# Two of the first layer's four full chunks computed in two rounded parts, in a recommendation tower kernel

## The chip, the cores and the metric

The kernel runs on one core of one Trainium2 chip. The metric is the device time of one execution in microseconds (us). It has five engines that run side by side and meet through semaphores: TensorE (PE, with its weight loads as PEld), VectorE (DVE), ScalarE (ACT), GpSimd (POOL) and SyncE (SP), which here only starts transfers.

## What is computed

For 1024 samples, 32 embedding rows of 32 numbers are gathered, one from each table. Two layers of a compressed interaction network follow, then a small dense tower:

```
e      = stack(tbl_f[ids[:, f]])              # b, 32 fields, 32 dims
z      = einsum('bhd,bmd->bhmd', e, prev)     # prev = e, then layer 1
cur    = relu(einsum('bpd,pn->bnd', z.reshape(b, h*m, d), W))   # n = 128
result = sum over d of concat(layer 1, layer 2)                 # b, 256
y      = (relu(relu(concat(result, ctx) @ W1 + b1) @ W2 + b2)) @ w3
```

All of it is float32.

## The kernel before, in words

The batch is cut in 8 blocks of 128 samples. A tile is 4 of the 32 dimensions for one block, so 64 tiles of 512 columns (4 x 128), and each tile has 4 slots, one for each dimension: 256 slots, numbered g, with t = g // 4 the tile and dd = g % 4.

**First layer.** It is symmetric in its two fields, so only the products of fields h and h + s with s from 0 to 16 are formed, against weights that hold both orders added. They lie in four full chunks of 128 rows (z1, n = 0 to 3) and a half chunk (n = 4). The transposed embeddings (x_t) are written to DRAM twice, one under the other, and read back in six replicated and shifted forms (x_rep, `replicate`, L186 to L203); ScalarE puts the first in PSUM (`place_r`, L285), VectorE multiplies it by the other five (`z1_chunk`, L389). TensorE multiplies the four full chunks in plain fp32 (`l1_full`, L495). The half chunk goes in two rounded parts (fp32r): ScalarE rounds (`half_high`, L291), VectorE subtracts (`half_low`, L394), one matmul with three stacked copies of 32 rows adds high x low, high x high and low x high (`l1_half`, L499). The result goes through relu to p_hi (ScalarE, `relu1`, L297) and p_lo (VectorE, `p_low`, L399), and into a sum over dimensions (`sum1`, L408/L411).

**Second layer.** For each slot there are 8 banks. A bank's product is three fp32r matmuls (`product`, L505 to L507: p_hi x w1_lo, p_hi x w1_hi, p_lo x w1_hi) with 512 columns, 4 fields by 128 outputs. Four banks go to ScalarE, which scales each 128-column part by one embedding column (`scale_bank`, L305), after which GpSimd folds the 16 parts to 2 with three additions (`fold_products`, L216, L219, L224). The other four go to VectorE, which multiplies and adds part by part (`multiply_add`, L427), taking the two folded parts as the start of its two chains. Each side has a ring of three PSUM banks.

**The order.** It is written out by hand. TensorE's loop over the slots g does, for c = 0 to 3, the ScalarE product of slot g + 2, then the VectorE product of slot g. In between: in dd == 0, behind c = 0 and c = 1, the full chunks 2 and 3 of tile t + 1, behind c = 2 its half chunk; in dd == 1 behind c = 2 the transposition for tile t + 3 (`turn_x`, L488, which waits for sum1); in dd == 3, behind c = 2 and c = 3, chunks 0 and 1 of tile t + 2. ScalarE's loop follows with relu1, take_x, place_r and half_high between its banks, VectorE's with p_low and sum1 in dd == 1, the five z1 chunks in dd == 2, and half_low in dd == 3. GpSimd does fold_products(g) and then starts one gather of a later block (L209), two for each of the first 16 slots; at the end of a block two small additions (L230, L233). fold(g) is what the text calls its three additions for slot g.

Of the kernel before, what the change touches and what calls it, by code (L numbers as in the profile page):

```python
# [5 lines left out]
F32 = mybir.dt.float32  # L6
F32R = mybir.dt.float32r
I32 = mybir.dt.int32
U32 = mybir.dt.uint32
ALU = mybir.AluOpType  # L10
ACT = mybir.ActivationFunctionType

P = 128
# [3 lines left out]
N1 = 128  # L17
N2 = 128
BLOCKS = BATCH // P
D_TILE = 4  # L20
COLS = D_TILE * P
T_BLOCK = DIM // D_TILE
TILES = BLOCKS * T_BLOCK
# [11 lines left out]
S_CHUNK = P // FIELDS  # L35
SHIFTS = FIELDS // 2 // S_CHUNK
HALF = FIELDS // 2
Z1_OPS = SHIFTS + 1

TOP1 = 512  # L40
# [3 lines left out]
L1_BANK, T_BANK = 0, 1  # L44
# [4 lines left out]
def build_dlrm(nc, ctx_t, ids, tables, w_top1, b_top1, w_top2, b_top2, w_top3, filt0, filt0_t, filt1, ident, out):  # L49
    es = ExitStack()  # L50
    with es:
        def sb(name, shape, dt):
            return es.enter_context(nc.sbuf_tensor(name, shape, dt))

        def sem(name):
            return es.enter_context(nc.semaphore(name))
# [8 lines left out]
        x_t = sb("x_t", [P, 2, P], F32)  # L65
        x_rep = sb("x_rep", [P, 2, SHIFTS + 2, COLS], F32)
        z1 = sb("z1", [P, SHIFTS + 1, COLS], F32)
        half_hl = sb("half_hl", [3 * 32, COLS], F32R)
        w0_in = sb("w0_in", [P, 2, SHIFTS + 1, N1], F32)
        w0_lhh = sb("w0_lhh", [3 * 32, N1], F32R)  # L70
# [48 lines left out]
        rep_in = [sem("rep_in_even"), sem("rep_in_odd")]  # L119
        z1_ready = sem("z1_ready")  # L120
        r_ready = sem("r_ready")
        half_hi = sem("half_hi")
        half_lo = sem("half_lo")
        w0_ready = sem("w0_ready")
        w0_hi_ready = sem("w0_hi_ready")
# [80 lines left out]
        @block.gpsimd  # L206
        def _(pool):
            def gather(k, f):
                nc.gpsimd.indirect_dma_start(  # L209
                    emb[:, k % 3, f, :], None, tables[f],  # L210
                    bass.IndirectOffsetOnAxis(ids_sb[:, k, f:f + 1].bitcast(U32), 0)).then_inc(gathered[k % 3], 16)

            def fold_products(g):
                s = g % 3
                pool.wait_ge(a_taken, A_BANKS * (g + 1))
                nc.gpsimd.tensor_tensor(scaled[:, s, 0:8, :], scaled[:, s, 0:8, :], scaled[:, s, 8:16, :],  # L216
                                        ALU.add).then_inc(halved, 1)
                pool.wait_ge(halved, 2 * g + 1)
                nc.gpsimd.tensor_tensor(scaled[:, s, 0:4, :], scaled[:, s, 0:4, :], scaled[:, s, 4:8, :],  # L219
                                        ALU.add).then_inc(halved, 1)  # L220
                pool.wait_ge(halved, 2 * g + 2)
                if g >= 3:
                    pool.wait_ge(mac, MACS * (g - 3) + 2)
                nc.gpsimd.tensor_tensor(fold[:, s, :, :], scaled[:, s, 0:2, :], scaled[:, s, 2:4, :],  # L224
                                        ALU.add).then_inc(folded, 1)

            def fold_sum1(k):
                wide = sum1_wide[:, k % 2, :]
                pool.wait_ge(sum1_done, T_BLOCK * (k + 1))
                nc.gpsimd.tensor_tensor(wide[:, 0:2 * P], wide[:, 0:2 * P], wide[:, 2 * P:4 * P],  # L230
                                        ALU.add).then_inc(sum1_folded, 1)
                pool.wait_ge(sum1_folded, 2 * k + 1)
                nc.gpsimd.tensor_tensor(sums[:, 0, k * P:(k + 1) * P], wide[:, 0:P], wide[:, P:2 * P],  # L233
                                        ALU.add).then_inc(sum1_folded, 1)

            pool.wait_ge(ids_in, 16)
            for f in range(FIELDS):
                gather(0, f)
            for g in range(SLOTS):
                fold_products(g)  # L240

                if g < BLOCK_SLOTS // 2:
                    for f in (2 * g, 2 * g + 1):
                        gather(1, f)
                else:
                    k = (g - BLOCK_SLOTS // 2) // BLOCK_SLOTS + 2
                    f = (g - BLOCK_SLOTS // 2) % BLOCK_SLOTS
                    if k < BLOCKS:
                        if f == 0 and k >= 3:
                            pool.wait_ge(mac, MACS * BLOCK_SLOTS * (k - 2))  # L250
                        gather(k, f)
                if g % BLOCK_SLOTS == BLOCK_SLOTS - 1:
                    fold_sum1(g // BLOCK_SLOTS)

        @block.scalar
        def _(act):
            act.wait_ge(w1_loaded, 16)
            nc.scalar.activation(w1_hi[:].rearrange("p c n -> p (c n)"), w1_raw, ACT.Copy).then_inc(w1_hi_ready, 1)
            act.wait_ge(w0_ready, 1)
            nc.scalar.activation(w0_lhh[:], w0_in[0:96, 0, SHIFTS, :], ACT.Copy).then_inc(w0_hi_ready, 1)  # L260
            act.wait_ge(ctx_loaded, 16 * 6)
            nc.scalar.activation(ctx_hhl[:], ctx_in[:], ACT.Copy).then_inc(ctx_hi, 1)
            nc.scalar.activation(wc_lhh[:], wc_in[:], ACT.Copy).then_inc(ctx_hi, 1)
# [14 lines left out]
            def place_r(t):  # L278
                act.wait_ge(rep_in[t % 2], 16 * REPS * (t // 2 + 1))
                act.wait_ge(x_taken, min(max(t + 2, 3), TILES))  # L280
                if t >= 1:
                    act.wait_ge(sum1_done, t)
                if t >= T_BLOCK + 2:
                    act.wait_ge(s2_taken, block_of(t - 2))
                nc.scalar.activation(ps[:, L1_BANK, :], x_rep[:, t % 2, 0, :], ACT.Copy).then_inc(r_ready, 1)  # L285

            def half_high(t):
                act.wait_ge(z1_ready, Z1_OPS * (t + 1))
                if t >= 1:
                    act.wait_ge(l1_done, t)  # L290
                nc.scalar.activation(half_hl[:], z1[0:96, SHIFTS, :], ACT.Copy).then_inc(half_hi, 1)  # L291
# [23 lines left out]
            for t in range(3):  # L315
                take_x(t)
            place_r(0)
            half_high(0)
            relu1(0)
            for g in range(A_LEAD):  # L320
                for c in range(A_BANKS):
                    scale_bank(g, c)
                if g == 0:
                    place_r(1)
                    half_high(1)
            for g in range(SLOTS):
                t, dd = g // D_TILE, g % D_TILE
                for c in range(A_BANKS):
                    if dd == 0 and c == 3 and t + 1 < TILES:
                        relu1(t + 1)  # L330
                    if g + A_LEAD < SLOTS:
                        scale_bank(g + A_LEAD, c)
                    if dd == 1 and c == 2:
                        if t + 3 < TILES:
                            take_x(t + 3)
                        if t % T_BLOCK == 0 and t:
                            take_sum2(block_of(t) - 1)
                    if dd == 1 and c == 3 and t + 2 < TILES:
                        place_r(t + 2)
                    if dd == 2 and c == 3 and t + 2 < TILES:  # L340
                        half_high(t + 2)
                if dd == 3 and t % T_BLOCK == T_BLOCK - 4 and t + 4 < TILES:
                    order_by_dim(block_of(t + 4))
# [19 lines left out]
        def _(dve):  # L363
# [2 lines left out]
            dve.wait_ge(w0_loaded, 32)  # L366
            w0_sum = w0_in[:, 0, :, :]
            nc.vector.tensor_tensor(w0_sum, w0_sum, w0_in[:, 1, :, :], ALU.add).then_inc(w0_ready, 1)
            dve.wait_ge(w0_hi_ready, 1)
            nc.vector.tensor_tensor(w0_lhh[0:32, :], w0_sum[0:32, SHIFTS, :], w0_lhh[0:32, :].bitcast(F32),  # L370
                                    ALU.subtract).then_inc(w0_lo_ready, 1)
            dve.wait_ge(w1_hi_ready, 1)
# [105 lines left out]
        def _(pe):  # L478
# [9 lines left out]
                nc.tensor.transpose(xt_ps, emb_df[:, k % 2, d:d + D_TILE, :].rearrange("p d f -> p (d f)"),  # L488
                                    eye[:]).then_inc(x_turned, 1)

            def l1_full(t, n):
                if n == 0:
                    pe.wait_ge(w0_ready, 1)
                    pe.wait_ge(z1_ready, Z1_OPS * (t + 1))
                nc.tensor.matmul(ps[:, L1_BANK, :], w0_in[:, 0, n, :], z1[:, n, :], start=(n == 0), stop=False)  # L495

            def l1_half(t):
                pe.wait_ge(half_lo, t + 1)
# [30 lines left out]
            pe.wait_ge(eye_in, 16)  # L529
            for t in range(3):  # L530
                turn_x(t)
            for n in range(SHIFTS):
                l1_full(0, n)
            pe.wait_ge(w0_lo_ready, 1)
            l1_half(0)
            pe.wait_ge(w1_lo_ready, 1)
            for g in range(A_LEAD):
                for c in range(A_BANKS):
                    for_act(g, c)
            l1_full(1, 0)  # L540
            l1_full(1, 1)
            for g in range(SLOTS):
                t, dd = g // D_TILE, g % D_TILE
                for c in range(A_BANKS):
                    if g + A_LEAD < SLOTS:
                        for_act(g + A_LEAD, c)
                    for_dve(g, c)

                    if dd == 0 and t + 1 < TILES:
                        if c < 2:  # L550
                            l1_full(t + 1, 2 + c)
                        elif c == 2:
                            l1_half(t + 1)
                    if dd == 1 and c == 2:
                        if t + 3 < TILES:
                            turn_x(t + 3)
                        if t % T_BLOCK == 0 and t:
                            turn_sum2(block_of(t) - 1)
                    if dd == 3 and c >= 2 and t + 2 < TILES:
                        l1_full(t + 2, c - 2)  # L560
            turn_sum2(BLOCKS - 1)

            pe.wait_ge(small_in, 16 * 5)
# [63 lines left out]
```

## Time and profile before

| | us |
|---|---|
| median of 3 runs | 1876.88 (1875.71 to 1877.93) |
| the profiled execution | 1877.48 |
| its span | 1875.7 |
| PE busy | 1736.5 (93%) |
| PE weight loads busy | 1268.9 (68%) |
| DVE busy | 1535.6 (82%) |
| ACT busy | 1285.4 (69%) |
| POOL busy | 1399.2 (75%) |

Busy time of TensorE is the union of matmuls whose recorded ends overlap, so it says less than the distance from one start to the next. Starts and lengths in a timeline are in us from the start of the span. In brackets behind a row stands how long its engine was idle before it and what ended that.

### The profile page before, as it was taken

The numbers are of one execution on the slowest core, as the hardware profiler recorded it, in microseconds if no ns is written. First come the engines' busy times: TensorE is split into PE (matmuls) and PEld (weight loads), VectorE is DVE, ScalarE is ACT, GpSimd is POOL, SyncE is SP. The second block draws the span as 40 slices with busy tenths as digits, with TensorE's granted clock in tenths as the row PEclk, the third lists the DMA queues.
The fourth block names the chain that finished last, engine by engine and source line by source line (L and its number), as shares of the span: only waits on it lengthen the run. The fifth ranks groups of instructions, "written<-read, shape, count | busy, mean of one in ns | idle before, by whom it ended". The sixth has DMA issues, their size and how long they took to land.

```text
span 1875.7 us, 27920 instructions
## 1 busy us (share of the span) xinstructions
PE 1736.5 (93%) x6872; PEld 1268.9 (68%) x6872; DVE 1535.6 (82%) x5127; ACT 1285.4 (69%) x4387; POOL 1399.2 (75%) x1044
## 2 busy tenths in 40 slices
PE   0389999999999999999999999999999999999998
PEld 0167777777777777777777777777777777777773
DVE  1169888888988898898888888888988898888881
ACT  1167777777777777677777777777777777777772
POOL 7079978777887887787788778877877876666670
PEclk9989999999999999999999999999999999999999
DMA  3222122122212221221221122222221211111100
GB/s 103 72 70 63 59 70 65 58 65 70 57 61 68 67 61 60 70 60 61 66 71 54 61 70 67 59 62 71 60 60 66 70 55 58 68 60 59 60 1 0
DMA packets 85190, 115.19 MB, mean 61 GB/s; under 512 B 16065, under 2 KB 37185, under 8 KB 84898
## 3 DMA queue, kind: packets, MB, share of 16 engines
q1 hardware_dynamic: 76834, 109.20, 16.7%
q0 software_dynamic: 8192, 4.21, 2.9%
q8 instruction: 54, 0.88, 0.2%
q14 instruction: 110, 0.90, 0.1%
HBM read 104.96 MB, written 8.39 MB: 60 GB/s over the span
## 4 chain that ended last, share of the span: by engine, by line
PE 81%; DVE 10%; issue 3%; POOL 2%; DMA 1%; SPq 1%; ACT 0%; DVEq 0%; POOLq 0%
PE ps L505 23%; PE ps L507 22%; PE ps L506 21%; PE ps L495 12%; DVE acc L427 7%; POOL emb L209 2%; DVE sum_wide L411 2%; PE ps L488 1%; PE ps L499 1%; DMA x_rep<-x_by_field 1%; PE ps L579 1%; DVE sum_rows L446 1%; SPq L196 1%; DMA x_by_field<-x_t 0%; SPq L186 0%
## 5 line engine op out<-in xcount | busy, mean ns | idle before, releaser
L305 ACT ACTIVATE scaled<-ps,emb 128x128 f32<-128x128 f32 x4096 | 1144.2, 373 | 289.3 <-PE ps L507 285.5
L427 DVE SCALAR_TENSOR_TENSOR acc<-ps,emb,acc 128x128 f32<-128x128 f32 x3328 | 954.9, 345 | 173.1 <-PE ps L507 170.5
L505 PE MATMUL ps<-w_lo,p_hi 128*128 128x512 f32 x2048 | 923.2, 451 | 10.5 <-ACT scaled L305 7.1
L216 POOL TENSOR_TENSOR scaled<-scaled 128x1024 f32<-128x1024 f32 x256 | 614.6, 2401 | 343.5 <-ACT scaled L305 342.4
L507 PE MATMUL ps<-w_hi,p_lo 128*128 128x512 f32 x2048 | 802.2, 392 | 0.0
L506 PE MATMUL ps<-w_hi,p_hi 128*128 128x512 f32 x2048 | 801.7, 391 | 0.0
L505 PEld LDWEIGHTS ps<-w_lo,p_hi 128*128 128x128 f32 x2048 | 386.8, 189 | 195.0 <-issue 62.5
L506 PEld LDWEIGHTS ps<-w_hi,p_hi 128*128 128x128 f32 x2048 | 385.6, 188 | 123.5 <-issue 60.5
L507 PEld LDWEIGHTS ps<-w_hi,p_lo 128*128 128x128 f32 x2048 | 384.6, 188 | 84.6
L219 POOL TENSOR_TENSOR scaled<-scaled 128x512 f32<-128x512 f32 x256 | 331.4, 1295 | 20.1
L209 POOL DMA_INDIRECT emb<-table,ids_sb x256 | 254.3, 993 | 48.7 <-issue 19.2
L495 PE MATMUL ps<-z,w_in 128*128 128x512 f32 x512 | 265.6, 602 | 26.1 <-DVE z L389 26.1
L389 DVE TENSOR_TENSOR z<-ps,x_rep 128x512 f32<-128x512 f32 (+1 forms) x320 | 217.7, 682 | 60.3 <-ACT ps L285 60.3
L224 POOL TENSOR_TENSOR fold<-scaled 128x256 f32<-128x256 f32 x256 | 189.5, 740 | 20.1
L427 DVE SCALAR_TENSOR_TENSOR acc<-ps,emb,fold 128x128 f32<-128x128 f32 x512 | 155.3, 345 | 43.8 <-PE ps L507 39.8
L291 ACT ACTIVATE half_hl<-z 96x512 fp32r<-96x512 f32 x64 | 40.5, 633 | 151.2 <-DVE z L389 151.2
L495 PEld LDWEIGHTS ps<-z,w_in 128*128 128x128 f32 x512 | 98.3, 192 | 51.6 <-issue 30.5
L488 PE MATMUL ps<-eye,emb_df 128*128 128x128 f32 x64 | 19.7, 308 | 93.9 <-ACT emb_df L269 50.5
L427 DVE SCALAR_TENSOR_TENSOR ps<-ps,emb,acc 128x128 f32<-128x128 f32 x256 | 89.6, 350 | 0.0
L488 PEld LDWEIGHTS ps<-eye,emb_df 128*128 128x128 f32 x64 | 9.0, 141 | 118.4 <-issue 117.1
L433 DVE TENSOR_TENSOR ps<-ps,acc 128x128 f32<-128x128 f32 x256 | 74.0, 289 | 0.0
L446 DVE SCALAR_TENSOR_TENSOR sum_rows<-ps,sum_rows 128x128 f32<-128x128 f32 x248 | 70.0, 282 | 0.0
(45 smaller groups left out, 391.3 us busy)
## 6 DMA issues: line engine op xcount, KB each, us to landing
x_rep<-x_by_field SPq DMA_DIRECT2D x320, 256.0 KB
x_rep<-x_by_field SPq DMA_DIRECT2D x64, 192.0 KB
x_by_field<-x_t SPq DMA_DIRECT2D x512, 16.0 KB
emb<-table,ids_sb POOLq DMA_INDIRECT x256, 4.9
scaled<-filt SPq DMA_DIRECT2D x1, 2048.0 KB, 10.0
t_w<-w_top SPq DMA_DIRECT2D x2, 512.0 KB, 10.2
w_in<-filt SPq DMA_DIRECT2D x1, 320.0 KB, 3.3
w_in<-filt_t SPq DMA_DIRECT2D x1, 320.0 KB, 3.6
```

The lines of the kernel that those rows point to most:

```text
L209: nc.gpsimd.indirect_dma_start(emb[:, k % 3, f, :], None, tables[f], bass.IndirectOffsetOnAxis(ids_sb[:, k, f:f + 1].bitcast(U32), 0)).the ...
L216: nc.gpsimd.tensor_tensor(scaled[:, s, 0:8, :], scaled[:, s, 0:8, :], scaled[:, s, 8:16, :], ALU.add).then_inc(halved, 1)
L219: nc.gpsimd.tensor_tensor(scaled[:, s, 0:4, :], scaled[:, s, 0:4, :], scaled[:, s, 4:8, :], ALU.add).then_inc(halved, 1)
L224: nc.gpsimd.tensor_tensor(fold[:, s, :, :], scaled[:, s, 0:2, :], scaled[:, s, 2:4, :], ALU.add).then_inc(folded, 1)
L305: one = nc.scalar.activation(scaled[:, g % 3, H_BANK * c + j, :], ps[:, A_AT + n % A_RING, j * N2:(j + 1) * N2], ACT.Copy, scale=field_sca ...
L389: nc.vector.tensor_tensor(z1[rows, n, :], ps[rows, L1_BANK, :], x_rep[rows, t % 2, 1 + n, :], ALU.mult).then_inc(z1_ready, 1)
L427: nc.vector.scalar_tensor_tensor(to, ps[:, D_AT + n % D_RING, j * N2:(j + 1) * N2], field_scalar(g, H_BANK * (A_BANKS + c) + j), before, A ...
L446: nc.vector.scalar_tensor_tensor(rows, chains_end(g), 0.0, rows, ALU.max, ALU.add).then_inc(summed, 1)
L495: nc.tensor.matmul(ps[:, L1_BANK, :], w0_in[:, 0, n, :], z1[:, n, :], start=(n == 0), stop=False)
L505: nc.tensor.matmul(to, p_hi[:, t % 2, cols], w1_lo[:, c, :], start=True, stop=False)
L506: nc.tensor.matmul(to, p_hi[:, t % 2, cols], w1_hi[:, c, :], start=False, stop=False)
L507: return nc.tensor.matmul(to, p_lo[:, t % 2, cols], w1_hi[:, c, :], start=False, stop=True)
```

## The change

Two of the four full chunks, n = 0 and 1, are no longer multiplied in fp32. ScalarE rounds both to fp32r in one operation (`z1_high`), GpSimd subtracts to get the low part in one operation (`z1_low`), and TensorE does three fp32r matmuls for each: low weights x high, high weights x high, high weights x low. The weights are rounded and split once at the start, by ScalarE and VectorE. The order of the chunks becomes 2, 3, 0, 1, so that the two fp32 chunks stand in dd == 3 and the two split ones in dd == 0.

```diff
+L1_ORDER = (2, 3, 0, 1)
+Z1_SPLIT = 2
...
+            def z1_low(t):
+                pool.wait_ge(z1_hi_ready, t + 1)
+                nc.gpsimd.tensor_tensor(z1_lo[:], z1[:, 0:Z1_SPLIT, :], z1_hi[:].bitcast(F32),
+                                        ALU.subtract).then_inc(z1_lo_ready, 1)
...
             for f in range(FIELDS):
                 gather(0, f)
+            z1_low(0)
             for g in range(SLOTS):
                 fold_products(g)
+                if g == 0:
+                    z1_low(1)
+
+                if g % D_TILE == 3 and g // D_TILE + 2 < TILES:
+                    z1_low(g // D_TILE + 2)
...
+            nc.scalar.activation(w0_hi[:], w0_in[:, 0, 0:Z1_SPLIT, :], ACT.Copy).then_inc(w0_hi_ready, 1)
...
+            def z1_high(t):
+                act.wait_ge(z1_ready, Z1_OPS * t + Z1_SPLIT)
+                if t >= 1:
+                    act.wait_ge(l1_done, t)
+                nc.scalar.activation(z1_hi[:], z1[:, 0:Z1_SPLIT, :], ACT.Copy).then_inc(z1_hi_ready, 1)
...
             place_r(0)
+            z1_high(0)
             half_high(0)
...
                     place_r(1)
+                    z1_high(1)
                     half_high(1)
...
+                    if dd == 2 and c == 2 and t + 2 < TILES:
+                        z1_high(t + 2)
                     if dd == 2 and c == 3 and t + 2 < TILES:
                         half_high(t + 2)
...
+            nc.vector.tensor_tensor(w0_lo[:], w0_sum[:, 0:Z1_SPLIT, :], w0_hi[:].bitcast(F32),
+                                    ALU.subtract).then_inc(w0_lo_ready, 1)
...
-            def l1_full(t, n):
-                if n == 0:
+            def l1_chunk(t, n):
+
+                if n == Z1_SPLIT:
                     pe.wait_ge(w0_ready, 1)
                     pe.wait_ge(z1_ready, Z1_OPS * (t + 1))
-                nc.tensor.matmul(ps[:, L1_BANK, :], w0_in[:, 0, n, :], z1[:, n, :], start=(n == 0), stop=False)
+                if n >= Z1_SPLIT:
+                    nc.tensor.matmul(ps[:, L1_BANK, :], w0_in[:, 0, n, :], z1[:, n, :], start=(n == Z1_SPLIT), stop=False)
+                else:
+                    pe.wait_ge(z1_lo_ready, t + 1)
+                    nc.tensor.matmul(ps[:, L1_BANK, :], w0_lo[:, n, :], z1_hi[:, n, :], start=False, stop=False)
+                    nc.tensor.matmul(ps[:, L1_BANK, :], w0_hi[:, n, :], z1_hi[:, n, :], start=False, stop=False)
+                    nc.tensor.matmul(ps[:, L1_BANK, :], w0_hi[:, n, :], z1_lo[:, n, :], start=False, stop=False)
...
                     if dd == 0 and t + 1 < TILES:
                         if c < 2:
-                            l1_full(t + 1, 2 + c)
+                            l1_chunk(t + 1, L1_ORDER[2 + c])
...
                     if dd == 3 and c >= 2 and t + 2 < TILES:
-                        l1_full(t + 2, c - 2)
+                        l1_chunk(t + 2, L1_ORDER[c - 2])
```

## Rows read from the trace of the kernel before

**Rows 1.** The page: busy time of each engine, and the chain that ended last.
```profile
PE 1736.5 (93%) x6872; PEld 1268.9 (68%) x6872; DVE 1535.6 (82%) x5127; ACT 1285.4 (69%) x4387; POOL 1399.2 (75%) x1044
...
PE 81%; DVE 10%; issue 3%; POOL 2%; DMA 1%; SPq 1%; ACT 0%; DVEq 0%; POOLq 0%
```

**Rows 2.** The chain in order of time, mid-run: start, how far it advances, what.
```profile
1005.64 0.86 PE ps L495 x2
1006.50 0.23 PE ps L505
```

**Rows 3.** Timeline of TensorE over one tile: start, length, line.
```profile
1000.98 1.02 PE L495 MATMUL ps<-z,w_in 128*128 128x512 f32 x2
...
1016.51 0.30 PE L488 MATMUL ps<-eye,emb_df 128*128 128x128 f32 x1 [0.70 <-DVE sum_wide L411]
...
1027.26 0.50 PE L505 MATMUL ps<-w_lo,p_hi 128*128 128x512 f32 x1
...
1028.06 1.02 PE L495 MATMUL ps<-z,w_in 128*128 128x512 f32 x2
```

**Rows 4.** Timeline of VectorE over the same tile: where its four slots begin.
```profile
1005.67 0.61 DVE L427 SCALAR_TENSOR_TENSOR acc<-ps,emb,fold 128x128 f32<-128x128 f32 x2
...
1007.91 1.13 DVE L427 SCALAR_TENSOR_TENSOR acc<-ps,emb,acc 128x128 f32<-128x128 f32 x4 [0.72 <-PE ps L507]
...
1013.13 0.61 DVE L427 SCALAR_TENSOR_TENSOR acc<-ps,emb,fold 128x128 f32<-128x128 f32 x2 [0.23 <-PE ps L507]
...
1019.60 0.61 DVE L427 SCALAR_TENSOR_TENSOR acc<-ps,emb,fold 128x128 f32<-128x128 f32 x2 [0.22 <-PE ps L507]
...
1021.63 0.68 DVE L389 TENSOR_TENSOR z<-ps,x_rep 128x512 f32<-128x512 f32 x1
...
1027.12 0.59 DVE L427 SCALAR_TENSOR_TENSOR acc<-ps,emb,fold 128x128 f32<-128x128 f32 x2
```

**Rows 5.** ScalarE: its timeline in dd == 2, and two groups by line.
```profile
1021.64 1.14 ACT L305 ACTIVATE scaled<-ps,emb 128x128 f32<-128x128 f32 x4 [0.22 <-PE ps L507]
...
1026.46 0.63 ACT L291 ACTIVATE half_hl<-z 96x512 fp32r<-96x512 f32 x1 [2.32 <-DVE z L389]
...
L262 ACT ACTIVATE ctx_hhl<-ctx_in 96x1024 fp32r<-96x1024 f32 x1 | 1.0, 1039 | 0.0
...
L269 ACT ACTIVATE emb_df<-emb 128x1024 f32<-128x1024 f32 x8 | 17.1, 2140 | 30.3 <-DMA emb<-table,ids_sb 30.3
```

**Rows 6.** GpSimd: one group by line, and its timeline in the same tile.
```profile
L216 POOL TENSOR_TENSOR scaled<-scaled 128x1024 f32<-128x1024 f32 x256 | 614.6, 2401 | 343.5 <-ACT scaled L305 342.4
...
1023.50 0.96 POOL L209 DMA_INDIRECT emb<-table,ids_sb  x1
...
1028.34 0.73 POOL L224 TENSOR_TENSOR fold<-scaled 128x256 f32<-128x256 f32 x1
...
1031.24 2.38 POOL L216 TENSOR_TENSOR scaled<-scaled 128x1024 f32<-128x1024 f32 x1 [1.07 <-ACT scaled L305]
```

**Rows 7.** Timeline of the start and first block, ScalarE, GpSimd and VectorE.
```profile
94.96 0.60 ACT L285 ACTIVATE ps<-x_rep 128x512 f32<-128x512 f32 x1 [2.64 <-DMA x_rep<-x_by_field]
...
113.46 2.41 POOL L216 TENSOR_TENSOR scaled<-scaled 128x1024 f32<-128x1024 f32 x1 [3.11 <-ACT scaled L305]
...
202.66 0.61 DVE L427 SCALAR_TENSOR_TENSOR acc<-ps,emb,fold 128x128 f32<-128x128 f32 x2 [0.58 <-POOL fold L224]
...
211.89 2.39 POOL L216 TENSOR_TENSOR scaled<-scaled 128x1024 f32<-128x1024 f32 x1
...
221.77 0.73 POOL L224 TENSOR_TENSOR fold<-scaled 128x256 f32<-128x256 f32 x1
...
224.04 0.61 DVE L427 SCALAR_TENSOR_TENSOR acc<-ps,emb,fold 128x128 f32<-128x128 f32 x2 [0.25 <-PE ps L507]
```

**Rows 8.** Timeline of VectorE: half_low in the first block and mid-run.
```profile
212.24 2.61 DVE L394 TENSOR_TENSOR half_hl<-z,half_hl 32x512 fp32r<-32x512 f32 x1
...
1029.17 0.76 DVE L394 TENSOR_TENSOR half_hl<-z,half_hl 32x512 fp32r<-32x512 f32 x1
```

More of the change, by code:

```diff
@@ L67, in build_dlrm @@
         z1 = sb("z1", [P, SHIFTS + 1, COLS], F32)
+        z1_hi = sb("z1_hi", [P, Z1_SPLIT, COLS], F32R)
+        z1_lo = sb("z1_lo", [P, Z1_SPLIT, COLS], F32R)
+        w0_hi = sb("w0_hi", [P, Z1_SPLIT, N1], F32R)
+        w0_lo = sb("w0_lo", [P, Z1_SPLIT, N1], F32R)
         half_hl = sb("half_hl", [3 * 32, COLS], F32R)
@@ L121, in build_dlrm @@
         r_ready = sem("r_ready")
+        z1_hi_ready = sem("z1_hi_ready")
+        z1_lo_ready = sem("z1_lo_ready")
         half_hi = sem("half_hi")
@@ L368, in _ @@
             nc.vector.tensor_tensor(w0_sum, w0_sum, w0_in[:, 1, :, :], ALU.add).then_inc(w0_ready, 1)
-            dve.wait_ge(w0_hi_ready, 1)
+            dve.wait_ge(w0_hi_ready, 2)
+            nc.vector.tensor_tensor(w0_lo[:], w0_sum[:, 0:Z1_SPLIT, :], w0_hi[:].bitcast(F32),
+                                    ALU.subtract).then_inc(w0_lo_ready, 1)
             nc.vector.tensor_tensor(w0_lhh[0:32, :], w0_sum[0:32, SHIFTS, :], w0_lhh[0:32, :].bitcast(F32),
@@ L531, in _ @@
                 turn_x(t)
-            for n in range(SHIFTS):
-                l1_full(0, n)
-            pe.wait_ge(w0_lo_ready, 1)
+            pe.wait_ge(w0_lo_ready, 2)
+            for n in L1_ORDER:
+                l1_chunk(0, n)
             l1_half(0)
@@ L539, in _ @@
                     for_act(g, c)
-            l1_full(1, 0)
-            l1_full(1, 1)
+            l1_chunk(1, L1_ORDER[0])
+            l1_chunk(1, L1_ORDER[1])
             for g in range(SLOTS):
```

## The prediction

> **What bounds the kernel now.** I read the page first: TensorE is busy 93% of the span and carries 81% of the chain that ended last, VectorE 10% [rows 1]. Then the chain in order of time: in the middle of the run it is a row of matmuls in which a product matmul of the second layer advances it by 0.23 us and a full-precision first-layer chunk (L495, two records) by 0.86 us [rows 2]. A tile repeats every 27.08 us, and the first layer is the only fp32 work in it [rows 3].
>
> TensorE is not alone. Twice per tile it waits for VectorE: turn_x waits 0.70 us for sum1, and in the dd == 3 slot the third VectorE product starts only at 1027.26, just after VectorE has ended the dd == 2 slot and begun the next at 1027.12 [rows 3, 4]. I write each slot's number as dd = g mod 4. But both of these waits hang on TensorE again: VectorE begins dd == 1 at 1013.13 and dd == 2 at 1019.60 directly behind a TensorE matmul, with a wait of 0.22 or 0.23 us, and from there to turn_x or to 1027.26 it is only its own work [rows 4]. So the loop closes through TensorE, and what is cut from TensorE in the dd == 0 slot moves the whole tile, as long as VectorE has room there. It has: it begins dd == 0 at 1005.67 and then waits 0.72 us at the second bank, and again at the third and fourth [rows 4].
>
> **Part 1, three one-pass matmuls for two of the four fp32 chunks.** The split chunks (n = 0, 1) stand in dd == 0, behind c = 0 and c = 1. Each falls from 0.86 us to three matmuls of the products' kind and shape (fp32r, 128x512), 3 x 0.23 = 0.69 [rows 2]. That is 0.17 a chunk, 0.34 us a tile. The bounds are an fp32 chunk's own step (0.43 a record, two in 0.86: three of that would be 1.29, a loss of 0.43 a chunk) and the product's. The product's row is nearest by far, the same type, shape and count of three, so 0.34; by the rounding of its rows 0.30 to 0.38. The other two chunks only change places with these; they stay fp32 and cost what they did. The weight halves (w0_hi on ScalarE, w0_lo on VectorE, one 128x256 operation each) are made while those engines wait for gathers: nothing.
>
> **Part 2, z1_high on ScalarE, 64 times 128x1024.** The nearest row is the 96x1024 rounding at 1.04 us; the other end is the 128x1024 copy with a permuted read, 2.14 [rows 5]. I take 1.04, since partitions run side by side and the read here is plain. Its place is after the third bank of dd == 2: that bank is done at 1021.64 + 1.14 = 1022.78, VectorE's second z1 chunk at 1021.63 + 0.68 = 1022.31 [rows 4, 5]. So it runs from 1022.7 to 1023.75, and the fourth bank behind it ends at about 1024.9 in place of 1024.1. The next instruction, half_high, sits idle 2.32 us until 1026.46 for VectorE's last chunk [rows 5], which covers the 1.04 (or the 2.14). TensorE next needs that fourth bank's buffer for the third ScalarE product of dd == 3, one product ahead of 1027.26: covered. Without the cover each microsecond would be one per tile. Cost: nothing.
>
> **Part 3, z1_low on GpSimd, 64 times 128x1024.** The same shape costs 2.40 us in fold_products [rows 6]. The output type is new there; on VectorE half_low, with an fp32r output of 32x512, takes 0.76 against 0.68 of a plain z1 chunk [rows 4, 8]. I take 2.41 and keep 1.9 and 4.8 (twice) as ends. It stands behind fold(dd == 3) and ahead of the gather that now starts at 1023.50, and waits for z1_high at 1023.75. What is queued behind it: that gather, then fold(dd == 0). z1_low runs 1023.85 to 1026.26, the gather starts at 1026.4, 2.9 us late. fold(dd == 0) now ends at 1028.34 + 0.73 = 1029.07 and will end at 1032.0; VectorE wants it at 1005.67 + 27.08 = 1032.75 [rows 4, 6]. The fold after that waits 1.07 us for ScalarE today, so it slips 2.9 - 1.1 = 1.8, from about 1035.8 (a fold is 4.6 to 4.8 us, part 4) to 1037.6, and is wanted at 1013.13 + 27.08 - 0.34 = 1039.9: 2.2 us left, 1.9 if a collision on VectorE (below) costs GpSimd 0.33. Then GpSimd waits for ScalarE again and is level. Cost in a steady tile: nothing. SyncE's queue gets no transfer and no wait; the gather's move is harmless, since it serves a later block. TensorE wants z1_lo at about 1032.5: covered by 6 us.
>
> **Part 4, the first 16 slots.** Here GpSimd has two gathers a slot. fold(2) starts at 113.46 and fold(16) at 211.89: 14 slots of 7.03 us, 28.1 a tile against TensorE's 27.08. From fold(2) at 113.46 on it never waits until past fold(17), which ends at 221.77 + 0.73 = 222.50; it has once already held VectorE up, by 0.58 us at 202.66 [rows 7]. Four z1_low (tiles 2 to 5) fall in that run: 4 x (2.41 + 0.08) = 9.96. The run starts 0.34 earlier, so fold(17) ends at 222.50 - 0.34 + 9.96 = 232.12. VectorE began that slot at 224.04, and this is a dd == 1 slot, without room. So the run stands 8.1 us later there, and TensorE's savings in iterations 0 to 4 are inside this. fold(16) is late too, but VectorE has its dd == 0 waits to take that up; fold(14), with three z1_low ahead of it, is 7.1 late, which the 8.1 contain. From slot 16 on there is one gather: 211.89 to 222.50 hold two folds and one gather of 0.96, so a fold is under 4.8 and a slot 5.8. A tile is then 4 x 5.8 + 2.5 = 25.7 us against 26.74, so GpSimd recovers. At the very start z1_high(0), z1_low(0) and the quicker first tile count nothing: the next step, place_r(1), waits 2.64 us for a transfer until 94.96 anyway [rows 7].
>
> **Sum.** Iterations 5 to 62 keep their saving: 58 x 0.34 = 19.7 us. Less 8.1 makes 11.6. The profiled execution took 1877.48 us (span 1875.7), so 1865.9; the median of the three runs shown is 0.6 below it, so 1865.3. With 0.30 to 0.38 a tile and 7 to 10 us lost at the start: 1862 to 1869.
>
> **A port on the way.** half_low, VectorE's only repeated operation with both inputs in SBUF, takes 0.76 us at 1029.17, but 2.61 at 212.24, where fold's first addition had begun at 211.89: it ended 0.56 us after that addition did [rows 8, 7]. In the changed kernel that addition runs from 1027.4 to 1029.8, so half_low should end near 1030.35 in place of 1029.93, 0.4 later. TensorE needs the bank behind it for a product at 1028.06 + 2 x 0.86 + 3 x 0.69 = 1031.85, and VectorE is done with it at 1029.93 + two steps of 0.3 = 1030.5, so some 1.2 us are free with the weight load's lead. The Trainium skill, "SBUF — State Buffer", Who interferes with whom, says that a VectorE instruction with two SBUF inputs and a GpSimd instruction that reads SBUF exclude each other for a whole instruction; the 2.61 us row agrees. By that rule the meeting depends on the start alone, which is rival C.
>
> **The rivals.**
> A. The first block hides its extra GpSimd work, and 63 tiles save 0.34: 21.4 us, 1855.5. For it: only one wait for GpSimd of 0.58 us today. Against it: the run without a wait [rows 7]. 0.11.
> B. GpSimd becomes the bound in every tile: z1_low ends later than I say. The point is 2.0 us later; beyond 1.9 each microsecond is paid 58 times. At 4.8 us for z1_low: 0.5 x 58 = 29, and 4 x 2.4 = 9.6 in the first block: 1904. For it: no GpSimd row writes fp32r; against it: the same shape is the steadiest row there. 0.05.
> C. The port: if fold's addition starts within the last microsecond before half_low, VectorE loses up to 1.85 us a tile. With z1_high at 2.14 it starts at 1028.5 and half_low ends at 1031.4, 0.3 past the free 1.2: 0.3 x 58 = 17, so 1883. Against it: it takes a z1_high twice as long. 0.04.
> D. The saving in dd == 0 turns into a VectorE wait and only the first block's 8.1 stays: 1885. Against it: VectorE waits there today. 0.04.
> E. The first block costs twice as much (the late folds also shift transfers or the clock): 16 us, 1873. 0.08, on the edge of what can be told.
> That the split isn't made at all can't be: the matmuls are written out.
>
> **Chances.** A measurement of this kernel can tell about 0.2%, 3.75 us, from no change. The forecast has 0.68, A 0.11, E 0.08 (half of it faster), so faster 0.83, same 0.04, and B, C, D slower 0.13. The range takes in the forecast, A and E, 1855 to 1874, and leaves out 0.13.
>
> **What would show it.** Right: a tile of 26.7 us in the middle; 1.73 us for two fp32 chunks in dd == 3 but 0.69 for each split one; half_high ends where it did, with an idle of about 1.3 before it; z1_low at 2.4 with a short wait for ScalarE; waits of VectorE for fold in slots 4 to 17 only, adding to some 8 us; slot 17 beginning near 232. Wrong: a tile of 27.1 (D), waits for fold or z1_low in every tile (B), half_low near 2 us throughout (C), slot 17 near 223 (A) or beyond 238 (E).

## The result, and the profile after

The changed kernel took 1866.1 us, the median of 4 runs (1865.85 to 1866.6), against 1877.41 for the kernel before on the same chip: a ratio of 0.9942, with a 95% interval of 0.9928 to 0.9955. The forecast was 1865.3. The profiled execution took 1866.05 us, its span 1864.2, 11.5 us less than before. That the total is so near is partly luck: the experiments below show one gain and two losses that the sum did not have, and two errors of the working cancel in the first block.

The page of the changed kernel, busy time, chain by engine, and groups by line (busy us, mean ns, idle before). L237 is `z1_low`, L311 `z1_high`, L426 `half_low`:

```profile
PE 1715.2 (92%) x7000; PEld 1294.0 (69%) x7000; DVE 1560.7 (84%) x5128; ACT 1339.7 (72%) x4452; POOL 1565.9 (84%) x1108
...
PE 73%; DVE 14%; POOL 6%; issue 4%; DMA 1%; SPq 1%; ACT 1%; DVEq 0%; POOLq 0%
...
L237 POOL TENSOR_TENSOR z_lo<-z,z_hi 128x1024 fp32r<-128x1024 f32 x64 | 153.6, 2400 | 60.4 <-ACT z_hi L311 60.4
...
L426 DVE TENSOR_TENSOR half_hl<-z,half_hl 32x512 fp32r<-32x512 f32 x64 | 82.6, 1290 | 3.3 <-ACT half_hl L317 1.4
...
L311 ACT ACTIVATE z_hi<-z 128x1024 fp32r<-128x1024 f32 x64 | 68.8, 1076 | 2.8 <-DVE z L421 2.7
```

GpSimd has gone from 75% to 84% and stands in the chain with 6% in place of 2 [rows 1]. Both new operations cost nearly what the nearest rows said: 2.40 us for 2.40, and 1.08 for 1.04.

TensorE's timeline mid-run, one split chunk behind a product, and the fp32 chunk behind c = 3 of dd == 3 in two tiles running:

```profile
1003.47 1.02 PE L529 MATMUL ps<-z,w_in 128*128 128x512 f32 x2
...
1005.72 0.39 PE L532 MATMUL ps<-z_hi,w_lo 128*128 128x512 f32 x1
1005.95 0.40 PE L533 MATMUL ps<-z_hi,w_hi 128*128 128x512 f32 x1
1006.18 0.39 PE L534 MATMUL ps<-z_lo,w_hi 128*128 128x512 f32 x1
1006.41 0.39 PE L544 MATMUL ps<-w_lo,p_hi 128*128 128x512 f32 x1
...
1030.17 1.02 PE L529 MATMUL ps<-z,w_in 128*128 128x512 f32 x2
```

The three matmuls start 0.23 us apart, 0.69 for the chunk, and a tile is 1030.17 - 1003.47 = 26.70 us in place of 27.08 [rows 3]. That is 0.38 less, where the working had 0.34.

The other engines in the same tile, in the timelines of ScalarE, GpSimd and VectorE, in this order:

```profile
1022.52 1.07 ACT L311 ACTIVATE z_hi<-z 128x1024 fp32r<-128x1024 f32 x1
...
1026.32 0.63 ACT L317 ACTIVATE half_hl<-z 96x512 fp32r<-96x512 f32 x1 [1.70 <-DVE z L421]
```
```profile
1018.63 2.40 POOL L224 TENSOR_TENSOR scaled<-scaled 128x1024 f32<-128x1024 f32 x1 [0.70 <-ACT scaled L331]
...
1023.67 2.40 POOL L237 TENSOR_TENSOR z_lo<-z,z_hi 128x1024 fp32r<-128x1024 f32 x1 [0.45 <-ACT z_hi L311]
...
1027.18 2.41 POOL L224 TENSOR_TENSOR scaled<-scaled 128x1024 f32<-128x1024 f32 x1
```
```profile
1029.03 1.12 DVE L426 TENSOR_TENSOR half_hl<-z,half_hl 32x512 fp32r<-32x512 f32 x1
```

half_high's idle has shrunk from 2.32 to 1.70 us [rows 5]: most of z1_high went into it (the working had 1.3 left). half_low began while GpSimd's first addition ran (1027.18 to 1029.59) and ended 0.56 us after it. In this tile nothing waits for that.

**The first block** is where GpSimd bound. From fold(2) on it waited for no other engine until past fold(17), just as before. The start of fold(2) and the end of fold(17) in its timeline:

```profile
114.27 2.41 POOL L224 TENSOR_TENSOR scaled<-scaled 128x1024 f32<-128x1024 f32 x1 [2.87 <-ACT scaled L331]
...
231.37 0.73 POOL L232 TENSOR_TENSOR fold<-scaled 128x256 f32<-128x256 f32 x1
```

VectorE waited for fold eight times between slots 5 and 17, 12.4 us in all. Its timeline shows two of these waits and the one at slot 17, and that of TensorE what it did behind it:

```profile
165.78 0.61 DVE L459 SCALAR_TENSOR_TENSOR acc<-ps,emb,fold 128x128 f32<-128x128 f32 x2 [3.30 <-POOL fold L232]
...
226.48 0.61 DVE L459 SCALAR_TENSOR_TENSOR acc<-ps,emb,fold 128x128 f32<-128x128 f32 x2 [3.26 <-POOL fold L232]
...
232.20 0.61 DVE L459 SCALAR_TENSOR_TENSOR acc<-ps,emb,fold 128x128 f32<-128x128 f32 x2 [1.09 <-POOL fold L232]
```
```profile
235.58 0.30 PE L520 MATMUL ps<-eye,emb_df 128*128 128x128 f32 x1 [2.51 <-DVE sum_wide L443]
...
236.91 0.63 PE L545 MATMUL ps<-w_hi,p_hi 128*128 128x512 f32 x1
237.34 0.63 PE L546 MATMUL ps<-w_hi,p_lo 128*128 128x512 f32 x1
```

Slot 17 began at 232.20, 8.16 us later than before; the working said 232.12 [rows 7]. But behind the 2.51 us wait of turn_x the matmuls start 0.43 us apart and not 0.23. The stretches of this trace (length; busy time and count of PE, PEld, DVE, ACT, POOL; granted clock; share and GB/s of the DMA) say why:

```profile
176.00:182.00 6.00, 5.88 (x15) 4.71 (x16) 2.93 (x12) 3.05 (x10) 5.38 (x6) 0.52 0.11 25
...
235.00:241.00 6.00, 5.42 (x18) 4.32 (x19) 3.86 (x15) 3.10 (x11) 5.67 (x5) 0.72 0.11 25
241.00:250.00 9.00, 9.00 (x37) 6.57 (x36) 8.97 (x30) 7.09 (x24) 7.67 (x6) 1.00 0.24 77
```

The granted clock fell to its lower level (1.2 of 2.4 GHz) around TensorE's waits of 2.51 us and, at 176, of 3.72 us. At 176 it cost nothing that can be seen, since GpSimd went on without a wait; at 235 GpSimd had just stopped binding, and the slow stretch was paid. One tile on, sum1 of the changed kernel and of the kernel before, in the two timelines of VectorE:

```profile
263.02 0.69 DVE L443 SCALAR_TENSOR_TENSOR sum_wide<-ps,sum_wide 128x512 f32<-128x512 f32 x1
```
```profile
253.70 0.68 DVE L411 SCALAR_TENSOR_TENSOR sum_wide<-ps,sum_wide 128x512 f32<-128x512 f32 x1
```

That is 9.32 us later than before, where 8.16 less one tile's saving would be 7.8: the slow stretch cost some 1.5 us.

**At the ends of blocks** the tile is 27.15 us, not 26.70, six times. Behind slot 31, in the timelines of GpSimd, VectorE and the weight loads:

```profile
328.09 0.75 POOL L243 TENSOR_TENSOR sum_wide<-sum_wide 128x256 f32<-128x256 f32 x1
328.93 0.45 POOL L246 TENSOR_TENSOR sums<-sum_wide 128x128 f32<-128x128 f32 x1
329.34 2.38 POOL L224 TENSOR_TENSOR scaled<-scaled 128x1024 f32<-128x1024 f32 x1
```
```profile
329.92 2.34 DVE L426 TENSOR_TENSOR half_hl<-z,half_hl 32x512 fp32r<-32x512 f32 x1
```
```profile
332.96 0.19 PEld L544 LDWEIGHTS ps<-w_lo,p_hi 128*128 128x128 f32 x1 [0.61 <-DVE acc L459]
```

There z1_low and the two small additions of the block's end (`fold_sum1`, L243 and L246) stand ahead of fold. Fold's first addition begins 0.58 us before half_low, half_low lasts 2.34 us, and TensorE waits for the bank behind it. This is rival C, in six tiles of 63.

The account from span to span: at the sum1 of tile 6 the changed kernel is 9.3 us late (263.02 against 253.70). From there to the last sum1 it takes 1529.4 us against 1549.2, 19.9 less. The end behind that is 0.9 us shorter, and why is open. 9.3 - 19.9 - 0.9 = -11.5, the 11.5 seen.

### The profile page after: what moved, and what is told of

It reads as the page before. It is cut to its first block, busy times and chain, and to the rows that moved or that the text cites. A ratio compares the mean times of both kernels' runs of the same rounds, so it can differ in the third digit from the quotient of the medians.

```text
span 1864.2 us, 28368 instructions
## 1 busy us (share of the span) xinstructions
PE 1715.2 (92%) x7000; PEld 1294.0 (69%) x7000; DVE 1560.7 (84%) x5128; ACT 1339.7 (72%) x4452; POOL 1565.9 (84%) x1108
## 4 chain that ended last, share of the span: by engine, by line
PE 73%; DVE 14%; POOL 6%; issue 4%; DMA 1%; SPq 1%; ACT 1%; DVEq 0%; POOLq 0%
PE ps L544 21%; PE ps L546 19%; PE ps L545 19%; DVE acc L459 8%; PE ps L529 5%; POOL emb L217 3%; POOL scaled L224 2%; DVE sum_wide L443 2%; PE ps L533 1%; PE ps L534 1%; PE ps L532 1%; DVE z L421 1%; PE ps L520 1%; POOL scaled L227 1%; DVE sum_rows L478 1%
## 5 line engine op out<-in xcount | busy, mean ns | idle before, releaser
L544 PE MATMUL ps<-w_lo,p_hi 128*128 128x512 f32 x2048 | 874.3, 427 | 14.0 <-ACT scaled L331 8.9
L227 POOL TENSOR_TENSOR scaled<-scaled 128x512 f32<-128x512 f32 x256 | 346.7, 1354 | 20.1
L217 POOL DMA_INDIRECT emb<-table,ids_sb x256 | 249.9, 976 | 49.1 <-issue 22.2
L237 POOL TENSOR_TENSOR z_lo<-z,z_hi 128x1024 fp32r<-128x1024 f32 x64 | 153.6, 2400 | 60.4 <-ACT z_hi L311 60.4
L529 PE MATMUL ps<-z,w_in 128*128 128x512 f32 x256 | 133.7, 605 | 26.0 <-DVE z L421 26.0
L520 PE MATMUL ps<-eye,emb_df 128*128 128x128 f32 x64 | 19.9, 310 | 100.4 <-ACT emb_df L289 51.6
L426 DVE TENSOR_TENSOR half_hl<-z,half_hl 32x512 fp32r<-32x512 f32 x64 | 82.6, 1290 | 3.3 <-ACT half_hl L317 1.4
L529 PEld LDWEIGHTS ps<-z,w_in 128*128 128x128 f32 x256 | 49.2, 193 | 39.0 <-issue 28.3
```

The lines of the kernel that those rows point to most:

```text
L217: nc.gpsimd.indirect_dma_start(emb[:, k % 3, f, :], None, tables[f], bass.IndirectOffsetOnAxis(ids_sb[:, k, f:f + 1].bitcast(U32), 0)).the ...
L237: nc.gpsimd.tensor_tensor(z1_lo[:], z1[:, 0:Z1_SPLIT, :], z1_hi[:].bitcast(F32), ALU.subtract).then_inc(z1_lo_ready, 1)
L544: nc.tensor.matmul(to, p_hi[:, t % 2, cols], w1_lo[:, c, :], start=True, stop=False)
```

## The experiments

My theory: the matmul side saves 0.385 us in each tile; z1_low costs some 11 us in the first block, by GpSimd's load with two gathers a slot; and the port costs 0.4 us at a block's end (I call it the port when half_low and a GpSimd operation meet and one waits for the other). Rivals: the first block is late for another reason, or the added work costs in every tile. Each kernel is compared with runs of the kernel before on the same chip; these medians lay between 1876.7 and 1878.0.

**1. Without the two-gather block.**

```diff
             for f in range(FIELDS):
                 gather(0, f)
+            for f in range(24):
+                gather(1, f)
             z1_low(0)
+            for f in range(24, FIELDS):
+                gather(1, f)
...
-                if g < BLOCK_SLOTS // 2:
-                    for f in (2 * g, 2 * g + 1):
-                        gather(1, f)
-                else:
+                if g >= BLOCK_SLOTS // 2:
```

> The 32 gathers of block 1 start right behind those of block 0 (24 ahead of z1_low(0), 8 behind it), so that slots 0 to 15 have no gather. Theory 1 (GpSimd, with two gathers a slot, was the bound until slot 17, and every microsecond of z1_low there was paid): tiles 0 to 5 run at 26.7 us, the waits of VectorE for fold in slots 5 to 17 are gone, no slow TensorE clock after 110 us; about 11 us less than the changed kernel, 1855. Rival (the first block is late for another reason: rounding on ScalarE, transfers, or the port): no more than 2 us less, 1864 to 1866. Second rival: 64 gathers at once hold up the transfers of x_rep, and the start is later by several us: 1858 to 1862.

Measured: 1853.49 us, ratio 0.9876 (0.986 to 0.9893), 12.6 less than the changed kernel and 1.5 less than I expected. No wait for fold is left, and the first block's tiles are 26.7 us. The stretch from 110 to 235 us, this kernel:

```profile
110.00:235.00 125.00, 121.50 (x509) 93.49 (x508) 113.12 (x373) 95.55 (x321) 96.17 (x63) 1.00 0.18 61
```

and the changed kernel's same stretch:

```profile
110.00:235.00 125.00, 115.45 (x467) 87.38 (x465) 104.16 (x342) 88.61 (x300) 112.41 (x85) 0.97 0.21 62
```

TensorE starts 42 more matmuls in the same time at a full clock, GpSimd is 16 us less busy. The first reading holds; place_r(0) is no later (75.5 against 75.8 us), so the early gathers held up no transfer that counts.

**2. The matmul side alone.**

```diff
-            z1_low(0)
...
-                    pe.wait_ge(z1_lo_ready, t + 1)
+                    pe.wait_ge(z1_hi_ready, t + 1)
...
-                    nc.tensor.matmul(ps[:, L1_BANK, :], w0_hi[:, n, :], z1_lo[:, n, :], start=False, stop=False)
+                    nc.tensor.matmul(ps[:, L1_BANK, :], w0_hi[:, n, :], z1_hi[:, n, :], start=False, stop=False)
```

> z1_low is left out; TensorE multiplies w0_hi by z1_hi twice, so the term high weights x low part is left out of the result. Everything else is the changed kernel. Theory 1: the matmul side alone saves 0.385 us in each of 63 tiles, 24.3 us, and the two-gather block gives back some 3 us where the old kernel gave 1.5: 1854 to 1855; half_low back at a mean near 0.8 us; no 0.4 us loss at the block ends. Rival (0.34 a tile as forecast, and a first block that costs nothing more without z1_low): 1856 to 1857. Rival (the slot's saving needs z1_low late for some reason of its own): 1866.

Measured: 1852.59 us, ratio 0.987 (0.9853 to 0.9886). VectorE waits for fold three times, 1.8 us; a tile is 26.70 us and so are the block ends that were 27.15; half_low has a mean of 861 ns. That is 1.4 us below my range, on the theory's side of both rivals. So z1_low costs 13.5 us in all. (This kernel leaves out the term high weights x low part.)

**3. The cost without the saving.**

```diff
-                if n >= Z1_SPLIT:
-                    nc.tensor.matmul(ps[:, L1_BANK, :], w0_in[:, 0, n, :], z1[:, n, :], start=(n == Z1_SPLIT), stop=False)
-                else:
-                    pe.wait_ge(z1_lo_ready, t + 1)
-                    nc.tensor.matmul(ps[:, L1_BANK, :], w0_lo[:, n, :], z1_hi[:, n, :], start=False, stop=False)
...
+                if n < Z1_SPLIT:
+                    pe.wait_ge(z1_lo_ready, t + 1)
+                nc.tensor.matmul(ps[:, L1_BANK, :], w0_in[:, 0, n, :], z1[:, n, :], start=(n == Z1_SPLIT), stop=False)
```

> All four full chunks are fp32 matmuls again, in the order 2, 3, 0, 1; z1_high and z1_low are still made and waited for, but not used. So it has the change's cost without its saving. Theory 1: 8 us for the first block, 1 to 2 for the clock after the long waits, and 0.4 at each of 7 block ends: 1887 to 1890 against 1877.4, with a tile of 27.1 mid-run. Rival (added work costs in every tile, and the true saving of TensorE is larger than it looks): mid-run tile over 27.2, 1892 or more. Rival (added work is free): 1877.

Measured: 1888.74 us, ratio 1.0062 (1.0045 to 1.0079). A tile mid-run is 27.1 us as before, a block's end 27.55. The added work costs 12 us, none of it in a plain tile.

**4. The gather ahead of z1_low in dd == 3.**

```diff
-                if g % D_TILE == 3 and g // D_TILE + 2 < TILES:
-                    z1_low(g // D_TILE + 2)
...
                         gather(k, f)
+                if g % D_TILE == 3 and g // D_TILE + 2 < TILES:
+                    z1_low(g // D_TILE + 2)
```

> In dd == 3 GpSimd starts its gather before z1_low and not behind it, so it no longer waits 0.44 us for z1_high and fold(dd == 0) starts 0.4 us earlier. Theory 1 (at a block's end half_low runs into fold's first addition, which has just begun, and TensorE waits 0.4 us for it): half_low shorter by 0.4 there (1.9 in place of 2.3) and by 0.4 in a plain tile, the 27.15 us tile at each block end back to 26.7 or 26.8: 2 to 3 us less, 1863 to 1864. Rival (the 0.4 us at a block's end comes from fold_sum1 or the transposition of the sums): no change, 1866.

Measured: 1864.24 us, ratio 0.9929 (0.9912 to 0.9945), 0.2 above my range; the interval overlaps that of the changed kernel, so the reading rests on the trace. The 27.15 us tiles at the block ends are all 26.7 now, so these 0.45 us were the port. The profiled execution gave the 2.7 us back in the first block, where one tile took 33.07. The timeline of this kernel, with GpSimd and VectorE there, and TensorE behind:

```profile
218.04 2.39 POOL L237 TENSOR_TENSOR z_lo<-z,z_hi 128x1024 fp32r<-128x1024 f32 x1
...
218.40 4.90 DVE L425 TENSOR_TENSOR half_hl<-z,half_hl 32x512 fp32r<-32x512 f32 x1
...
220.38 2.35 POOL L224 TENSOR_TENSOR scaled<-scaled 128x1024 f32<-128x1024 f32 x1
...
223.99 0.80 PE L543 MATMUL ps<-w_lo,p_hi 128*128 128x512 f32 x1 [2.74 <-DVE acc L458]
```

half_low waited out z1_low and then fold's addition, which followed without a gap: 4.90 us, and TensorE stood 2.74. The two tiles before this one had the same meeting (4.90 us, TensorE standing 2.75) and took 30.5. What the third has beside it is the clock:

```profile
223.30:230.10 6.80, 6.11 (x14) 4.79 (x15) 4.75 (x19) 1.14 (x4) 6.47 (x5) 0.50 0.20 75
```

For 6.8 us it was at its lower level, and GpSimd then waited 2.09 us for ScalarE, so it no longer bound. The 33.07 are the port and the clock together.

**5. z1_low twice.**

```diff
+        spare = sb("spare", [P, Z1_SPLIT, COLS], F32R)
...
+                nc.gpsimd.tensor_tensor(spare[:], z1[:, 0:Z1_SPLIT, :], z1_hi[:].bitcast(F32), ALU.subtract)
                 nc.gpsimd.tensor_tensor(z1_lo[:], z1[:, 0:Z1_SPLIT, :], z1_hi[:].bitcast(F32),
                                         ALU.subtract).then_inc(z1_lo_ready, 1)
```

> Each z1_low is done twice (the first into a spare buffer), 2.48 us more on GpSimd in every tile. Theory 1 (fold of dd == 1 has 1.9 us to spare in the changed kernel, what goes beyond it is paid in every tile): 0.6 us in each of some 57 tiles, 33 us, 4 x 2.48 = 10 in the first block, 1 to 2 at each block end: 1908 to 1918, a mid-run tile of 27.3 us, VectorE waiting for fold in dd == 1. Rival (GpSimd has no such room, each microsecond is paid): 2.48 x 61 = 151, over 2000. Rival (VectorE's waits for TensorE in dd == 0 take it all): 1876.

Measured: 1961.8 us, ratio 1.045 (1.0432 to 1.0467), a tile of 28.26 us. A miss: 44 us above the top of my range, about half way to the first rival. In a plain tile:

```profile
1001.33 3.44 DVE L428 TENSOR_TENSOR half_hl<-z,half_hl 32x512 fp32r<-32x512 f32 x1
...
1001.84 2.38 POOL L225 TENSOR_TENSOR scaled<-scaled 128x1024 f32<-128x1024 f32 x1
...
1005.47 0.51 PE L546 MATMUL ps<-w_lo,p_hi 128*128 128x512 f32 x1 [1.28 <-DVE acc L461]
```

TensorE waits for a bank behind half_low, and not VectorE for fold. And half_low was recorded as begun 0.5 us ahead of the addition that it then waited for. At the ends of blocks VectorE does wait for fold (3.06 and 1.1 us), TensorE then waits 2.5 to 2.7 us and the granted clock falls to 0.50, all six times; these tiles take 30.5 us where the changed kernel's take 27.4.

**6. z1_high twice.**

```diff
+        spare = sb("spare", [P, Z1_SPLIT, COLS], F32R)
...
+                nc.scalar.activation(spare[:], z1[:, 0:Z1_SPLIT, :], ACT.Copy)
                 nc.scalar.activation(z1_hi[:], z1[:, 0:Z1_SPLIT, :], ACT.Copy).then_inc(z1_hi_ready, 1)
```

> Each z1_high is done twice (the first into a spare buffer), so z1_low and with it fold(dd == 0) come 0.96 us later. ScalarE itself has the time (1.70 us idle before half_high). Theory 1 (the port, rival C of the prediction): fold's first addition now starts near 1028.1 in the mid-run tile and half_low, at 1029.0, lasts until about 1031.1, 2.1 us in place of 1.1; TensorE waits some 0.35 us for the bank behind it: a tile of 27.0 to 27.1, 1882 to 1888. Rival (half_low and GpSimd don't exclude each other, or the wait is absorbed): 26.7 a tile, 1866 to 1868.

Measured: 1875.04 us (1873.46 to 1878.77), ratio 0.9989 (0.998 to 0.9999), a tile of 26.88 us. half_low is 2.07 us as said:

```profile
1008.73 2.39 POOL L225 TENSOR_TENSOR scaled<-scaled 128x1024 f32<-128x1024 f32 x1
...
1009.60 2.07 DVE L428 TENSOR_TENSOR half_hl<-z,half_hl 32x512 fp32r<-32x512 f32 x1
...
1012.37 0.19 PEld L546 LDWEIGHTS ps<-w_lo,p_hi 128*128 128x128 f32 x1 [0.35 <-DVE acc L461]
```

The place and the length were right, the price was half of mine: the weight load waits 0.35 us, the tile is 0.18 longer. One microsecond more on ScalarE, which has it idle, takes away 8.9 of the 11.3 us that the change brings, by way of the port.

**7. Early gathers in the kernel before.** The edit is that of experiment 1, without z1_low.

> The kernel before, with the 32 gathers of block 1 moved up behind those of block 0. Theory 1: the kernel before lost only 1.5 us to the two-gather block: 1875.2, 0.1% less. Rival (early gathers help for another reason than GpSimd's load, so they help here as much as in the changed kernel): 1864.

Measured: 1877.81 us, ratio 1.0004 (0.9994 to 1.0013). The rival is out; the 1.5 us that I expected are not seen (the profiled span is 0.6 shorter).

**8. Early gathers and the gather first, together.**

> The changed kernel with both edits: early gathers, and the gather ahead of z1_low in dd == 3. Theory 1: the gains add, 1853.5 less 0.43 x 7 = 3 us: 1850.5, with every block end at 26.7 and 27.4. Rival (the gain of the second edit lay in the first block): 1853.5.

Measured: 1853.26 us, ratio 0.9871 (0.9854 to 0.9887). The block ends are 26.73 and 27.41 us, as expected, and half_low's mean is 960 ns; but the median is only 0.2 below that of experiment 1, and so on the rival's figure and not on mine. Between the second sum1 and the last it is 2.2 us quicker in the trace. The time to the second sum1 is 117.8 us here and 117.0 there; over the runs with at most two split chunks it went from 115.2 to 117.8, with no edit that would explain it. So 2.2 us are seen in the trace and the medians don't show them. Of the kernels that compute the whole result, this and experiment 1 are the fastest of the study.

**9. Three chunks in parts**, on top of experiment 8.

```diff
-L1_ORDER = (2, 3, 0, 1)
-Z1_SPLIT = 2
+L1_ORDER = (3, 0, 1, 2)
+Z1_SPLIT = 3
...
-                    if dd == 2 and c == 2 and t + 2 < TILES:
+                    if dd == 2 and c == 3 and t + 2 < TILES:
                         z1_high(t + 2)
```

> Three of the four full chunks in parts, on top of early gathers and the gather ahead of z1_low; order 3, 0, 1, 2, z1_high and z1_low on 1536 columns, z1_high behind the fourth bank of dd == 2. TensorE's own saving would be 0.17 to 0.19 us more a tile (26.5). Theory 1 (GpSimd is next: z1_low of 3.6 us ends near 1029.3, where fold(dd == 0) used to be half done; fold of dd == 1 is late by some 0.3 us, and half_low waits for z1_low's end): nothing more is gained, 26.7 to 27.3 a tile, 1853 to 1890, VectorE waiting for fold. Rival (TensorE alone counts, GpSimd still has room): 26.5 a tile, 1842.

Measured: 1917.27 us, ratio 1.021 (1.0193 to 1.0227), a tile of 27.65. Outside my range. Again half_low meets fold's first addition and TensorE waits behind it:

```profile
1024.54 2.41 POOL L224 TENSOR_TENSOR scaled<-scaled 128x1024 f32<-128x1024 f32 x1
1024.65 2.84 DVE L426 TENSOR_TENSOR half_hl<-z,half_hl 32x512 fp32r<-32x512 f32 x1
...
1028.19 0.50 PE L544 MATMUL ps<-w_lo,p_hi 128*128 128x512 f32 x1 [0.86 <-DVE acc L459]
```

That this is the port and not GpSimd's load is shown by experiment 11.

**10 and 11. Moving half_low alone.** No work changes. Experiment 10 is number 5 with half_low two products earlier:

```diff
-                        if dd == 3 and q == 5:
+                        if dd == 3 and q == 3:
                             half_low(t + 2)
```

> The kernel with z1_low done twice, and half_low two VectorE products earlier in its slot (q == 3 in place of 5), so that it runs in the gather, about 1.1 us ahead of fold's first addition, and not 0.5 us ahead of it. No work is added or taken away. Theory 1 (the 1.56 us a tile of that kernel is TensorE waiting for a bank behind a half_low that the port holds up, 3.44 us long): half_low back to 0.7 us, a tile of 26.8 to 27.3, which is what the late folds alone give, 1905 to 1920 in place of 1961.8. Rival (the late folds themselves cost the 1.56 us): half_low shorter, but 28.2 a tile and about 1960.

Measured: 1949.94 us (1943.62 to 1953.26), ratio 1.0393 (1.0375 to 1.041), a tile of 27.8. Outside my range, between theory and rival. half_low is 1.0 us (it now waits out the end of z1_low), but only 0.45 of the 1.56 us a tile has gone:

```profile
1182.53 2.37 POOL L239 TENSOR_TENSOR z_lo<-z,z_hi 128x1024 fp32r<-128x1024 f32 x1
...
1184.42 1.03 DVE L428 TENSOR_TENSOR half_hl<-z,half_hl 32x512 fp32r<-32x512 f32 x1
```

The waits of this kernel now name GpSimd (who waited for whom; us in total, times, longest):

```profile
DVE acc L461 <- POOL fold L233: 191.5, 104, 3.6
```

GpSimd's work in a tile is 4 x 5.72 + 2 x 2.4 + 0.1 = 27.8 us, just the tile. So the theory was half wrong: 1.1 us of number 5's excess was GpSimd's load, 0.45 the port. In the last tiles, which have no gather, the earlier half_low meets z1_low for 2.8 us, and a tile went from 27.1 up to 27.6.

Experiment 11 is number 9 with it eight products later:

```diff
-                        if dd == 3 and q == 5:
+                        if dd == 3 and q == 13:
                             half_low(t + 2)
```

> The kernel with three chunks in parts, and half_low eight VectorE products later in its slot (q == 13 in place of 5): by then the banks that TensorE waits for are given back, whatever the port does. GpSimd's work in a tile is 4 x 5.72 + 3.5 = 26.4 us there. Theory 1 (of its 27.65 us a tile, about 1 us is TensorE waiting for a bank behind a half_low held up 2.8 us by the port): 26.5 to 26.9 a tile and 1 us more at each block end, where GpSimd has its two additions: 1848 to 1862 in place of 1917. Rival (GpSimd's load is what makes it slow): 27.5 a tile, 1910 or more.

Measured: 1860.0 us, ratio 0.99 (0.9884 to 0.9917), a tile of 26.67, inside the range. Moving one VectorE instruction in its own queue took away 57 us. So in number 9 it was where half_low stood, and not GpSimd's load, that cost the microsecond a tile. The gain of the third chunk still goes nowhere: VectorE waits for fold 106 times, 106.7 us, since GpSimd's 26.4 us and a 0.33 us meeting fill the tile, with more at a block's end (27.9).

## Why the prediction was right, point by point

**Part 1, the matmuls.** Right, and mis-sized by 0.04: a tile fell by 0.385 and not 0.34. The 0.86 of the chain was the fp32 chunk without what it does to its neighbours, whose products start 0.69 us apart beside it and 0.68 elsewhere. Over 57 tiles this is 2.6 us more.

**Part 2, z1_high.** Right: 1.08 us for 1.04, and its cover held (experiment 3: no cost in a plain tile).

**Part 3, z1_low.** The duration and its place were right to 0.2 us. The step that failed is "2.2 us left, 1.9 if a collision": I read the room from one deadline, that of fold(dd == 1). What counts once the work repeats is how long GpSimd idles in a whole tile, 0.45 + 0.70 = 1.15 us. Experiments 5 and 10 show it: z1_low done twice made the tile 1.1 us longer even with half_low moved away from fold's addition. In this kernel z1_low found room by either reading, so the step cost the forecast nothing. Rival B's point was therefore too far out, and its price at a doubled z1_low, 1904, too low; 1961.8 was measured.

**Part 4, the first block.** The mechanism is right. The 232.20 for 232.12 at slot 17 is luck: the run of folds began 1.15 us later than I had it (114.27 for 113.12), and grew by 8.8 us and not by 9.96 (fold(2) to the end of fold(17) took 109.0 us before and 117.8 after). From fold(2) to fold(16) each of the four z1_low cost 2.27 us and not my 2.49, and behind that one meeting with half_low, 0.3 us, no longer happened. Why the run began late is open. VectorE's waits for fold came to 12.4 us and not to some 8. What the sum left out is the clock behind the long wait, about 1.5 us. I had named it in rival E only, at a price that was not worked out.

**The port.** The plain tile was right (half_low ended 0.56 us after the addition). I worked it out for the plain tile alone. At a block's end fold_sum1's 1.25 us push the addition to where half_low is caught, 0.45 us in six tiles: 2.7 us. In experiments 4, 5, 6 and 9 half_low ended some 0.55 us behind the GpSimd operation that it met, whatever its own start. The Trainium skill, "SBUF — State Buffer", Who interferes with whom, says that such a pair excludes each other, and the runs agree. By that section the one that issues first has the port. In experiment 5 half_low's record begins 0.5 us ahead of the addition's, and it still waited until 0.55 us after it, so the order of recorded starts does not tell who waits.

**The sum.** 2.6 us more gain in the tiles and 0.9 at the end of the run (not explained), 1.5 and 2.7 us more loss: they nearly cancel, so 1865.3 for 1866.1. A and D are out by the first block and by the tile, and E by slot 17, which began at 232.20 and not beyond 238. B did not happen, and C at the block ends only, but each is there in a kernel one step away (B in 10, C in 5, 6 and 9).

## What to carry to other kernels

Work put on an engine that idles in every period is free at most up to the whole of its idle time in the shortest period, and not up to the slack of one deadline; look also for the stretch in which the engine has extra duties, here the two-gather block and the block's end, since that is where it is paid. When work moves to GpSimd, list the VectorE operations with both inputs in SBUF and see which GpSimd operation they now meet: where such an operation stands in VectorE's queue was worth 57 us in one kernel here. And before splitting more work, take away the load that only the start has: the early gathers gave the changed kernel 12.6 us, more than the change itself, and the kernel before nothing (experiment 7), since only with z1_low did that load bind for more than a moment.

## What the runs showed of the hardware

A VectorE operation that is held up by GpSimd can lose twice: with two GpSimd operations back to back it took 4.90 us in place of 0.68, having begun 0.36 us after the first of them. In other meetings it got in between them, and then GpSimd's next operation took 0.33 us more (1.61 for 1.28). A gather running beside half_low did not lengthen it (0.68 us at 159.07, in the changed kernel). In the changed kernel TensorE's granted clock was at its lower level for 3.4 us behind a wait of 2.51 us and for 6.8 us around one of 3.72, and at full through the 0.70 us waits of every tile. The length of a wait alone does not tell: in experiment 4 two waits of 2.75 us left the clock at full and a third of 2.74 did not, and in experiment 9 three of six waits of 2.1 us at block ends were followed by the lower level and three were not.
